# A two-layer graph network on one core: blocks of 512 nodes in natural order instead of 500 nodes, 125 to a group

### Which function is being tuned?

```python
h = relu(layernorm(x))
# layer 0
out = h @ W_self + b_self
for r in range(3):
    agg = segment_sum(h[src] * (edge_type == r), dst)
    out += relu((h + agg) @ W1[r] + b1[r]) @ W2[r] + b2[r]
x = x + out
# layer 1
h = relu(layernorm(x))
deg = 1 + in_degree(dst); norm = deg[src]**-0.5 * deg[dst]**-0.5
x = x + (segment_sum((h @ W_gcn)[src] * norm, dst) + b_gcn) @ W_dense + b_dense   # edges and self loops
```

### What does the change do?

A block is now 512 nodes in natural order: four groups of 128 consecutive rows. The last block has 272 nodes in groups of 128, 128 and 16. The tensors that hold edges keep 125 partitions (`EP`). A block moves in one DMA instead of two, and the last one in one DMA for each group. TensorE's products on the last block use 272 columns or three groups; ScalarE's and VectorE's operations on it mostly keep their full size. The block before the last is written out apart from TensorE's loop, and layer 1 has eight blocks written out after its loop instead of four.

```diff
-    P, J = 125, 4
+    P, J = 128, 4
     BN = P * J
-    NB = N // BN
+    NB = -(-N // BN)
+    LAST = N - (NB - 1) * BN
+    TAIL = [min(P, LAST - j) for j in range(0, LAST, P)]
...
-    x_blocks = x.rearrange("(b p j) d -> b p j d", p=P, j=J)
+    def in_blocks(a):
+        return a[0:(NB - 1) * BN, :].rearrange("(b j p) d -> b p j d", p=P, j=J)
...
+                    def load_tail(to, source, width, signal, n):
+                        for j in range(1, len(TAIL)):
+                            sp.dma_start(to[0:TAIL[j], j, 0:width], tail_rows(source, j)).then_inc(tail_in, 16)
+                        sp.wait_ge(tail_in, 16 * (len(TAIL) - 1) * n)
+                        sp.dma_start(to[0:TAIL[0], 0, 0:width], tail_rows(source, 0)).then_inc(signal, 16)
...
-                            mm = split_product(pe, hid_bank[s % 2][:, 0:BN],
+                            mm = split_product(pe, hid_bank[s % 2][:, 0:cols],
                                                (w1_hi[:, at, m * 128:(m + 1) * 128], w1_lo[:, at, m * 128:(m + 1) * 128]),
-                                               (g_hi[r][:, k, :], g_lo[r][:, k, :]), k == 0, k == KC - 1)
+                                               (g_hi[r][:, k, 0:cols], g_lo[r][:, k, 0:cols]), k == 0, k == KC - 1)
...
-                        for j in range(J):
-                            mm = split_product(pe, out_bank[j][0:P, :],
+                        for j in range(tiles):
+                            mm = split_product(pe, out_bank[j][:, :],
                                                (hid_hi[s % 2][:, j * P:(j + 1) * P], hid_lo[s % 2][:, j * P:(j + 1) * P]),
...
-                        early(b)
-                        first(b, STEPS - KC)
-                        second(b, STEPS - KC - 1)
+                        early(b, False, LAST, len(TAIL))
+                        first(b, STEPS - KC, cols=LAST)
+                        second(b, STEPS - KC - 1, tiles=len(TAIL))
                         for s in range(STEPS - KC + 1, STEPS):
-                            first(b, s)
+                            first(b, s, cols=LAST)
...
-                                mm = pe.matmul(u_bank[c][:, 0:BN], tile.xr[:, c * 128:(c + 1) * 128],
-                                               tile.select[:, :], start=False, stop=(r == R - 1))
+                                mm = pe.matmul(u_bank[c][:, 0:cols], tile.xr[:, c * 128:(c + 1) * 128],
+                                               tile.select[:, 0:cols], start=False, stop=(r == R - 1))
...
                         if left > 1:
-                            aggregate1(b + 1, turn, i + 1)
-                        for j in range(1, J):
+                            aggregate1(b + 1, turn, i + 1, J if left > 2 else len(TAIL))
+                        for j in range(1, J if left > 1 else len(TAIL)):
                             multiply(b, i, j)
...
-                    with pe.Fori(1, NB - 1) as b:
+                    with pe.Fori(1, NB - 2) as b:
                         body(b)
+                    body(NB - 2, False, LAST, len(TAIL))
                     last(NB - 1)
```

More of the change, by code:

```diff
@@ L38, in build_program, with tail_rows @@
     ROUND = 12582912.0
-    ABSENT = 2.0 * N
+    ABSENT = 2.0 * NB * BN
     STEPS = R * KC
     PICKS = 4
-    assert NB * BN == N and KC * 128 == D and EJ * P == E
-    PARTS = ((0, 112), (112, P))
-    x_blocks = x.rearrange("(b p j) d -> b p j d", p=P, j=J)
-    out_blocks = out.rearrange("(b p j) d -> b p j d", p=P, j=J)
+    assert KC * 128 == D and EJ * EP == E and BN == 2 ** 9 and 1 < len(TAIL) < J
+    def in_blocks(a):
+        return a[0:(NB - 1) * BN, :].rearrange("(b j p) d -> b p j d", p=P, j=J)
+    x_blocks, out_blocks = in_blocks(x), in_blocks(out)
     mid = nc.dram_tensor("mid", [N, XW], F32, kind="Internal").ap()
-    mid_blocks = mid.rearrange("(b p j) d -> b p j d", p=P, j=J)
+    mid_blocks = in_blocks(mid)
+    def tail_rows(a, j):
+        at = (NB - 1) * BN + j * P
+        return a[at:at + TAIL[j], :]
     gcn_t_dram = nc.dram_tensor("gcn_t_dram", [128, KC * D], F32, kind="Internal").ap()
@@ L113, in build_program @@
             sb("relation_0_w2", [128, KC, D], F32, at)
-            before = sb("before", [P, W, EJ], F32, at)
-            mask = sb("mask", [P, W, EJ], BF16, at)
-            tri, tri_16 = sb("tri", [P, P], F32, at), sb("tri_16", [P, P], BF16, at)
+            before = sb("before", [EP, W, EJ], F32, at)
+            mask = sb("mask", [EP, W, EJ], BF16, at)
+            tri, tri_16 = sb("tri", [EP, EP], F32, at), sb("tri_16", [EP, EP], BF16, at)
             sb("relation_1_rest", [128, 56], F32, at)
             bias_rows = sb("bias_rows", [R + 1, D], F32, at)
-            ones, b1_rows = sb("ones", [P, 128], F32, at), sb("b1_rows", [STEPS, 128], F32, at)
+            ones, b1_rows = sb("ones", [R + 1, 128], F32, at), sb("b1_rows", [STEPS, 128], F32, at)
         w2_hi = sb("w2_hi", [128, R * KC, D], F32R, layer0)
         (w1_whole, w1_lo), (w2_whole, w2_lo) = (low_in_place(n, [128, R * KC, D], layer0) for n in ("w1", "w2"))
-        h_wide = sb("h0", [128, J, D], F32, layer0)
-        h = h_wide[0:P]
-        x_in = sem("x_in")
+        h = sb("h0", [P, J, D], F32, layer0)
+        x_in, tail_in = sem("x_in"), sem("tail_in")
         class Rows:
@@ L340, in build_program @@
         nodes = Nodes("nodes0", layer0, 0)
-        prt, qidx, rank = (sb(n, [P, EJ], F32, layer0) for n in ("prt", "qidx", "rank"))
-        iota_p, iota_q = (sb(n, [P, k], F32, layer0) for n, k in (("iota_p", P), ("iota_q", NB * J)))
-        deg, root, y2 = (sb(n, [P, NB * J], F32, layer0) for n in ("deg", "root", "y2"))
+        prt, qidx, rank = (sb(n, [EP, EJ], F32, layer0) for n in ("prt", "qidx", "rank"))
+        with ExitStack() as at:
+            iota_p, iota_q = (sb(n, [EP, k], F32, at) for n, k in (("iota_p", P), ("iota_q", NB * J)))
+        root, y2, deg = (sb(n, [P, NB * J], F32, layer0) for n in ("root", "y2", "deg"))
         top = sb("top", [128, 2], F32, layer0)
@@ L409, in build_program @@
                 sb("before_xr", [128, D + 8], F32, at)
-                srcf, dstf, typef, blk, loc, row4, col, bucket = (
-                    sb(n, [P, EJ], F32, at) for n in ("srcf", "dstf", "typef", "blk", "loc", "row4", "col", "bucket"))
-                ints, iota_w = sb("ints", [P, 3, EJ], I32, at), sb("iota_w", [P, W], F32, at)
+                srcf, dstf, typef, blk, col, bucket = (
+                    sb(n, [EP, EJ], F32, at) for n in ("srcf", "dstf", "typef", "blk", "col", "bucket"))
+                ints, iota_w = sb("ints", [EP, 3, EJ], I32, at), sb("iota_w", [EP, W], F32, at)
                 bg_rows = sb("bg_rows", [KC, 128], F32, at)
@@ L442, in turns @@
             def turns(engine, body):
-                with engine.Fori(0, NB // TURN - 1) as t:
+                with engine.Fori(0, NB // TURN - 2) as t:
                     for i in range(TURN):
                         body(TURN * t + i, t, i, NB)
-                for i in range(TURN):
-                    body(NB - TURN + i, NB // TURN - 1, i, TURN - i)
+                for i in range(2 * TURN):
+                    body(NB - 2 * TURN + i, NB // TURN - 2 + i // TURN, i % TURN, 2 * TURN - i)
             stored_rows = sem("stored_rows")
@@ L491, in _ @@
                     load(res, 0, res_in)
-                    with sp.Fori(0, NB - 1) as b:
+                    with sp.Fori(0, NB - 2) as b:
                         sp.wait_ge(t_done, 2 * (b + 1))
@@ L496, in _ @@
                         load(res, b + 1, res_in)
+                    sp.wait_ge(t_done, 2 * (NB - 1))
+                    load_tail(h, x, D, x_in, 1)
+                    store(NB - 2)
+                    load_tail(res, x, D, res_in, 2)
                     sp.wait_ge(z_done, STEPS * NB - KC)
@@ L520, in body1 @@
                         if left == 1:
-                            for j in range(J):
+                            for j, k in enumerate(TAIL):
                                 sp.wait_ge(evacuated1, J * b + J + j + 1)
[L523 to L526, removed]
+                                sp.dma_start(tail_rows(out, j), res1[i][0:k, j, 0:D]).then_inc(stored1[i], 16)
+                            sp.wait_ge(stored1[i], 16 * (turn + len(TAIL)))
                             return
                         sp.wait_ge(evacuated1, J * (b + 1) + J)
[L529 to L532, removed]
+                        sp.dma_start(out_blocks[b], res1[i][:, :, 0:D]).then_inc(stored1[i], 16)
+                        sp.wait_ge(stored1[i], 16 * (turn + 1))
+                        if left > RES + 1:
                             load1(b + RES, i)
+                        elif left > RES:
+                            load_tail(res1[i], mid, XW, res_in1[i], 3)
                     turns(sp, body1)
@@ L624, in gather1, with add_bias @@
                                 .then_inc(rows1[tile].gathered, 16)
-                    def add_bias(b, place):
```

(100 more changed lines are left out.)

84 lines of the change are left out of this document (41 added, 43 removed).

### What does the profiler show before the change?

The page is one execution under the profiler, slowest core; times in us unless marked ns, Lnnn a source line. Parts: engine busy times, 40 slices in busy tenths (PEclk is TensorE's granted clock), DMA queues, the critical chain, the costliest instruction groups (busy, mean ns, idle before and its releaser), DMA issues.

```text
span 2026.9 us, 27756 instructions
## 1 busy us (share of the span) xinstructions
PE 2000.3 (99%) x8960; PEld 1617.5 (80%) x8960; DVE 1194.4 (59%) x2472; ACT 880.5 (43%) x1485; POOL 357.7 (18%) x386
## 2 busy tenths in 40 slices
PE   7999999999999999999999999999999998999999
PEld 5778888888888888888888888888888886888887
DVE  6755555555555555556555555555455635778885
ACT  4534344353443434434434344344343435565563
POOL 1101101101011010110110101101101013755552
PEclk9999999999999999999999999999999998999999
DMA  5310202202012022020220211202202024456563
GB/s 173 111 52 24 67 3 67 67 6 67 25 50 65 6 69 64 10 67 16 55 69 7 68 41 32 64 6 67 69 8 68 24 76 114 130 175 172 154 174 115
DMA packets 47136, 136.57 MB, mean 67 GB/s; under 512 B 8742, under 2 KB 8758, under 8 KB 39447
## 3 DMA queue, kind: packets, MB, share of 16 engines
q1 hardware_dynamic: 37436, 115.35, 20.2%
q0 software_dynamic: 9600, 20.59, 3.8%
q10 hardware_dynamic: 42, 0.02, 0.0%
HBM read 104.76 MB, written 42.17 MB: 72 GB/s over the span
## 4 chain that ended last, share of the span: by engine, by line
PE 95%; DVE 2%; ACT 1%; DMA 1%; issue 0%; SPq 0%; POOL 0%; POOLq 0%; DVEq 0%; ACTq 0%
PE out_bank L266 18%; PE out_bank L267 18%; PE out_bank L268 18%; PE hid_bank L266 11%; PE hid_bank L268 11%; PE hid_bank L267 10%; PE sum_bank L1127 3%; PE sum_bank L1118 2%; PE sum_bank L1261 1%; PE hid_bank L1261 1%; PE sum_bank L1254 1%; PE hid_bank L1254 1%; PE out_bank L1290 1%; DMA h<-in_x 0%; DVE w_lo L374 0%
## 5 line engine op out<-in xcount | busy, mean ns | idle before, releaser
L266 PE MATMUL hid_bank<-g_hi,w_hi 128*128 128x500 f32 x960 | 377.7, 393 | 0.0
L268 PE MATMUL hid_bank<-g_hi,w_lo 128*128 128x500 f32 x960 | 374.7, 390 | 0.0
L266 PE MATMUL out_bank<-w_hi,hid_hi 128*125 128x512 f32 x944 | 374.4, 397 | 0.1
L267 PE MATMUL out_bank<-w_lo,hid_hi 128*125 128x512 f32 x944 | 374.0, 396 | 0.0
L267 PE MATMUL hid_bank<-g_lo,w_hi 128*128 128x500 f32 x960 | 373.6, 389 | 0.0
L268 PE MATMUL out_bank<-w_hi,hid_lo 128*125 128x512 f32 x944 | 371.8, 394 | 0.0
L860 DVE TENSOR_TENSOR hid_lo<-hid_bank,hid_hi 128x500 fp32r<-128x500 f32 x236 | 160.2, 679 | 347.4 <-ACT hid_hi L690 347.4
L680 ACT ACTIVATE g_hi<-sum_bank 128x500 fp32r<-128x500 f32 x240 | 140.6, 590 | 314.6 <-DVE sum_bank L849 314.6
L686 ACT ACTIVATE hid_bank<-hid_bank,b_col 128x500 f32<-128x500 f32 x240 | 155.7, 649 | 241.4 <-PE hid_bank L268 241.4
L266 PE MATMUL out_bank<-ws_hi,g_hi 128*125 128x512 f32 x640 | 253.9, 397 | 3.2 <-DVE g_lo L962 2.6
L268 PE MATMUL out_bank<-ws_hi,g_lo 128*125 128x512 f32 x640 | 253.5, 396 | 0.0
(11 more groups left out here) (196 smaller groups left out, 2428.0 us busy)
## 6 DMA issues: line engine op xcount, KB each, us to landing
res<-mid SPq DMA_DIRECT2D x20, 903.0 KB
h<-in_x SPq DMA_DIRECT2D x20, 896.0 KB
res<-in_x SPq DMA_DIRECT2D x20, 896.0 KB
mid<-res SPq DMA_DIRECT2D x19, 903.0 KB
out<-res SPq DMA_DIRECT2D x19, 896.0 KB
w_whole<-in_L_gnn_W SPq DMA_DIRECT2D x6, 1024.0 KB, 14.4
res<-mid SPq DMA_DIRECT2D x20, 104.8 KB
h<-in_x SPq DMA_DIRECT2D x20, 104.0 KB
```

Source lines behind the costliest of these rows:

```text
L266: pe.matmul(bank, s_hi, m_hi, start=start, stop=False)
L267: pe.matmul(bank, s_hi, m_lo, start=False, stop=False)
L268: return pe.matmul(bank, s_lo, m_hi, start=False, stop=stop)
```

### How fast was the old version?

| | |
|---|---|
| median of three runs | 2026.35 us (2022.73 to 2027.74) |
| the profiled execution's own time | 2028.44 us |
| its span in the profile | 2026.9 us |
| TensorE busy (matmuls) | 2000.3 us, 99%, 8960 instructions |
| TensorE weight loads | 1617.5 us, 80% |
| VectorE busy | 1194.4 us, 59% |
| ScalarE busy | 880.5 us, 43% |
| GpSimd busy | 357.7 us, 18% |
| chain that ended last | TensorE 95%, VectorE 2%, ScalarE 1%, DMA 1% |
| mean granted TensorE clock | 0.995 |

### Did it help?

The kernel now needs 1.1% less time.

| | before | after |
|---|---|---|
| median | 2027.05 us (4 runs, 2022.73 to 2029.25) | 2004.56 us (4 runs, 2003.78 to 2005.57) |
| the profiled execution: time, span | 2028.44 us, 2026.9 us | 2005.57 us, 2004.0 us |
| TensorE busy, matmuls | 2000.3 us, 8960 | 1974.3 us, 8896 |
| VectorE, ScalarE busy | 1194.4, 880.5 us | 1200.5, 889.1 us |

The ratio is 0.9892, with a 95% interval of 0.9875 to 0.9909: 22.5 us faster. TensorE is still busy 99% of the span and 95% of the chain.

The account below looks back on a forecast made before the run. TensorE was taken to bound nearly the whole kernel. Added 17.0 us less removed 29.1 us gave -12 us; 3 us of stalls given back left -9 us: 2017 us, range 2009 to 2025.

Parts of the forecast that it names:

- That TensorE bounds the kernel and the time follows its intervals: Whole kernel: TensorE busy 99% of the span, chain of waits 95% TensorE, so time follows the sum of its matmul intervals.
- The short last block, 29 us saved and 3 given back: Last block: eightieth group removed 13.9 us, 272 columns 14.8 us, dropped transposes 0.4 us; about 3 us of stalls given back.
- the 132 forecast: Last block's 272-column products: 132 ns each said to be reachable, from a transpose's 96 ns with its own weight load.
- That 12 more columns cost 5 ns: 19 full blocks, 168 products each: 512 columns instead of 500 add 5 ns each, 16.0 us, at 0.417 ns a column.
- That the products which already had 512 columns keep their 232.5 ns: 512-column products in both layers: 232.5 ns each, used only to cost the removed eightieth group's 60 products at 13.9 us.
- the strongest way to slower was a weight-bound product and a late gather: Last block and layer 1's start: 0.19 us weight-load floor leaves 39 of 95 ns, gather some 8 us late: 2034 us.
- No bucket of edges needed another round: New block borders: a bucket of over 64 edges would cost far more; given little chance.

### Why was the prediction wrong in its size?

Three kinds of product fill TensorE's time: the first products (weights W1 times a whole block, 144 in a block), the second products (a group's hidden values times W2, 36 in a group) and the group products (a group's features times the self or the fused weight, 12 in a group and layer). What one costs is its interval, the mean time from one start to the next.

The kernel got 22.5 us faster (2027.05 to 2004.56 us), where 9 were forecast and the range ended at 2009 us.

**That TensorE bounds the kernel and the time follows its intervals: right.** It is busy 99% of the span before and after, and moving the two tiles of one weight, without any other change to TensorE's work, moved the time by 10.0 us.

**The short last block, 29 us saved and 3 given back: right.** With TensorE working the last block at full size again the kernel took 2029.81 us, so the short block is worth 25.3 us, some of the fourth group's work being hidden behind the last store in that run. This is the main cause of the outcome: without it the change is no gain (2029.81 against 2027.39 us before). A 272-column product takes 127.6 ns, against the 132 forecast, and the 188 ns that the trace records for its weight load are no floor. TensorE waits 1.8 us for hidden tiles in the short block, against the 3 forecast. The Trainium skill, in "TensorE: Matmul & The Clock Gate", section "LDWEIGHTS (loading the stationary operand)", gives the weight load as about P / 1.2 ns, which is an estimated 107 ns for 128 columns. The interval of 127.6 ns leaves room for that; the recorded load of 188 ns does not show it.

**That 12 more columns cost 5 ns: right, but the change in the kernel does not show it by itself.** First products went from 227.2 to 232.0 ns, and their tiles moved with the change too: with all tiles placed alike 512 columns took 228.3 ns. At one placement, in the changed kernel, 272 columns took 127.6 ns and 512 took 232.0 ns, 0.435 ns a column or 5.2 ns for 12. The forecast had its 0.417 ns from a first and a second product, whose tiles lie differently, so that it came out so near was partly luck. The Trainium skill, same page, section "Back-to-back issue gap", has N / 2.4 + 2.5 ns for an isolated matmul, which is the same 5 ns for 12 columns. For the level it would give an estimated 216 ns at 512 columns; none of the three kinds has a mean below 227 ns in any run here, and the measurement decides.

**That the products which already had 512 columns keep their 232.5 ns: this step failed.** The sum multiplied the removed group by that interval and let the other 79 groups stand. But the 1896 group products with the self and fused weights fell from 232.4 to 227.1 ns, which is 1896 x 5.3 ns = 10.0 us, and the second products from 232.7 to 232.2, another 1.4 us. With the 0.6 us of the 272-column products (144 x 4.4 ns) and the 1.2 us of smaller waits that is 13.2 of the 13.5 us missed. The cause lies in where the operands are. With the two tiles of these weights moved by 384 bytes and nothing else changed for TensorE, the interval went to 232.9 ns and the kernel to 2014.52 us, 10.0 us more. With the width alone put back to 125 columns in 11 of 12 of these products it went to 231.5 ns in the mean and the kernel to 2010.57 us, 6.0 us more. So losing the one costs all of the 10 us and losing the other 6 of them, and the change brought both: groups of 128 columns at multiples of 512 bytes, in tiles that happen to start at the same offset modulo 512 as the weight. That also explains why full blocks of layer 0 grew only from 82.05 to 82.54 us (forecast 0.83 us more), and those of layer 1 shrank from 15.55 to 15.43 us.

**That the strongest way to slower was a weight-bound product and a late gather: neither came.** The gather at the start of layer 1 took 5.08 us against 5.06 before, and from layer 0's last addition of a product to its landing 12.3 us passed instead of 12.8. No bucket of edges needed another round: the aggregation products stayed at 12 for each block and layer.

What stays open: which property of the addresses decides. The changed kernel and its variants place the tiles at shifts of 128 bytes and multiples of it, and they don't tell a modulus of 512 from another. The distance seems to matter, and not only whether it is zero: the products that compute the fused weight took 228.8 ns before, their two tiles 64 bytes apart modulo 512, 232.4 ns after the change at 128 apart, and 226.7 ns with all large tiles at the same offset. Open as well is what leaves stationary operands of 125 columns at 232.8 ns in one stretch and at 226.7 ns in another. It is neither the feature buffer nor the instruction: within one block of layer 1 the first group was slow and the other three, from the same buffer, fast, and the same loop instructions took 2.80 us for a group in one pass and 2.72 us in a later one. That what ran just before bears on it is likely, but not shown.

### What carries over to other kernels?

Where TensorE is the bound, a tile size sets three things at once: how many products there are, how many columns each has, and where every tile behind it lands in memory. Cost the third with the other two, or measure it: read the interval from start to start for each kind of product, and if kinds of the same shape differ, compare the start addresses of their operands. A remainder block is worth cutting short even where other engines come close to limiting it: here that took back 1.8 us of some 27.

### What did the runs show of the hardware?

The mean time from one 512-column float32r product to the next was between 227 and 233 ns, by the placement of the stationary and the moving tile, with stationary operands of 128 columns. The products for the fused weight, the same code in the same shape, had 228.8 ns before, 232.4 ns after the change and 226.7 ns with their operands placed alike. Where the tiles are placed alike the interval of the group products settles at 226 to 227 ns. Where they are 128 bytes apart it goes through fixed patterns: 229 and 238 ns in turn, or 228, 230, 233, 241, 232, 231, 232 ns with a peak at every seventh product; one run shows both. With 125 columns and tiles placed alike it stayed at 226.7 ns or near 232.8 ns for a whole stretch, also for the same instructions in two passes of a loop, so that placement and width alone do not settle it. Ordering four small tiles anew was worth 24.1 us, about as much as the whole change studied here (22.5 us). The Trainium skill, in "SBUF — State Buffer", section "Who interferes with whom", gives TensorE two independent read ports, one for the moving operand and one for the weight load. The trace doesn't agree with full independence: the interval depends on the two addresses together, since both at 128 and both at 0 modulo 512 gave 227 to 228 ns, and one at each gave 232 or more. That the two reads disturb each other is the likeliest mechanism, but only argued; the runs show the dependence, not its place.
